# Keeping a spiking layer's spikes by step instead of by time

## The chip, the cores and the metric

The kernel runs on all eight cores of one Trainium2 chip. Each core has one batch row; the cores exchange nothing. A core has five engines that run at the same time, each in its own order: TensorE (PE, with its weight loads listed as PEld), VectorE (DVE), ScalarE (ACT), GpSimd (POOL) and SyncE (SP, which here only starts transfers). They wait for each other through semaphores. The metric is the device time in microseconds (us) of the slowest core. The profile is that of one execution, on its slowest core.

## The reference, cut to what matters

The reference applies four blocks to x of shape (8, 512, 128), each with a layer norm in front and a residual sum: a linear attention with a convolution, a mixture of 8 experts (top 2), a spiking block, and the same mixture again. The change lies in the spiking block, in its feed-forward layer (FFN):

```
def lif_step(v, x_t):
    v = v + (x_t - v) * 0.5
    s = (v - 1.0 >= 0)          # the spike
    v = v * (1.0 - s)           # reset
    return v, s

h1 = einsum('btd,fd->btf', x1, W1) + b1      # 128 -> 512 features
s1 = lif_scan(h1)                            # lif_step along t, 512 steps
h2 = einsum('btf,df->btd', s1, W2) + b2      # 512 -> 128
ffn_out = lif_scan(h2)
out = layernorm(x1 + ffn_out, ln2_g, ln2_b)
```

The spike of a step depends on all steps before it, so the layer is a chain of 512 steps.

## The kernel before, in words

A core holds its 512 tokens as two halves of 256, A and B. Features lie on the 128 partitions; the FFN's 512 features are four chunks ("columns", `FCH = 4`) of 128. Every stage is written out by hand per engine: what an engine does first is the order of its statements, and there is no planner.

**Guess and proof.** The chain of 512 steps is not run one by one. For each half, `segments` cuts the 256 steps into 16 segments of 16 (`LONG = 16`) and runs all 16 side by side, each after 26 warm-up steps from zero. One DVE instruction then makes one step of all segments and all four columns (128x64). The membrane values so guessed lie in `f_guess` by step: column, then step within the segment (r, 16), then segment (s, 32 for both halves). So the 16 segments of a half at the same step are adjacent, and two neighbouring times of a segment are 32 fp32 elements apart. The guess is then used, and proved behind it:

- `ffn_spikes` (DVE, L1340) compares the guess with the threshold and writes the spikes, 0 or 1 in bf16, to `f_spike`, in order of time.
- `lif2` (PE, L565) multiplies them with the second layer's weights, split into three bf16 parts: 4 columns x 3 parts = 12 matmuls of 256 columns.
- `ffn_keep` (ACT, L815) makes of each spike the factor 0.5 or 0 in `f_keep`, in order of time, two columns an instruction. These go into the exact scan.
- `ffn_check` (DVE, L1347) runs that scan, one instruction a column, and then compares in one instruction (L1360) the spikes that the exact values give with `f_spike`. The outcome, `mismatch`, is 0 or 1.
- `count_ffn` (PE, L512) sums the mismatches over partitions; ACT reads the sum. Only where it isn't zero, the branch `prove_behind` on POOL (L954, with `run`, L917) does the half again, step by step.
- `fill_out` (ACT, L822) takes the second layer's product to `d_in`; `out_check` (DVE, L1364) runs the output layer's scan on it, keeps its spikes and compares them.

**The order around the change.** Half A: on DVE the spikes follow the last steps of A's segments; then stand two steps of half B's segments, the four scans with one step of B after each (`meanwhile`, L1024), the comparison, nine more steps of B, and `out_check(A)`. Then come the layer norm of A and the features of the second mixture's first unit (A2). PE has in order the matmuls of `lif2`, the four of `count_ffn`, nine fillers (`keep_warm`, L322: matmuls whose result is not used), the last count and the tokens.

Half B is laid into the mixture of A2 (PE L651, ACT L845, DVE L1456). DVE makes B's spikes after the gate product of expert 3, and scans, comparison and `out_check(B)` after that of expert 4. ACT makes `f_keep` after expert 4's second silu, and `d_in` after weighing expert 3. PE runs `lif2(B)` after the up products of expert 4, and `counts_and_g(B)` (L606: count, six fillers, last count, tokens) after those of expert 5. Up products of expert 6 stand behind it.

The functions that the diff touches and their callers:

Of the kernel before, what the change touches and what calls it, by code (L numbers as in the profile page):

```python
# [26 lines left out]
def build_program(nc, dram):  # L27
    fp32 = mybir.dt.float32
    fp32r = mybir.dt.float32r
    bf16 = mybir.dt.bfloat16  # L30
    u32 = mybir.dt.uint32
    i32 = mybir.dt.int32
    ALU = mybir.AluOpType
    ACT = mybir.ActivationFunctionType
# [3 lines left out]
    N, C = dram["x"].shape  # L38
    P = 128
# [6 lines left out]
    FCH = F // P  # L46
# [3 lines left out]
    V_TH, DECAY, HALF = 1.0, 0.9, 0.5  # L50
# [4 lines left out]
    HT, HN = TILES // HALVES, N // HALVES  # L55
# [3 lines left out]
    SHORT, LONG = 8, 16  # L59
# [6 lines left out]
    with ctx:  # L66
        def sb(name, shape, dt=fp32):
            return ctx.enter_context(nc.sbuf_tensor(name, shape, dt))

        def sem(name):  # L70
            return ctx.enter_context(nc.semaphore(name))
# [24 lines left out]
        lif2_part = sb("lif2_part", [P, 3, FCH, C], bf16)  # L96
# [53 lines left out]
        f_u = experts_f[:, 0:FCH]  # L150
        f_guess = experts_f[:, FCH:2 * FCH].rearrange("p c (r s) -> p c r s", r=LONG)
# [6 lines left out]
        F_LEAD = -(-WARM_F // LONG)  # L158
        f_steps = sb("f_steps", [P, FCH, LONG, F_LEAD + N // LONG])
        f_keep = sb("f_keep", [P, FCH, N + 1], bf16)  # L160
        f_spike = sb("f_spike", [P, FCH, N], bf16)
        d_in = sb("d_in", [P, 1, N])
        d_u = sb("d_u", [P, 1, N])
        d_keep = sb("d_keep", [P, 1, N + 1], bf16)
# [2 lines left out]
        ffn = Layer(BEHIND, f_in, 0, f_u, f_keep, f_spike, WARM_F)  # L167
# [3 lines left out]
        mismatch = sb("mismatch", [P, FCH + 1, HN], bf16)  # L171
# [22 lines left out]
        def bank(name):  # L194
# [18 lines left out]
        s = namedtuple("Signals", signals)(*[sem(n) for n in signals])  # L213
# [5 lines left out]
        of_half = [namedtuple("HalfSignals", half_signals)(*[sem(f"{n}_{h}") for n in half_signals])  # L219
                   for h in range(HALVES)]  # L220
# [24 lines left out]
        def lif2_bank(h):  # L245

            return side0 if h == B else side1
# [19 lines left out]
        def span(h):  # L267
            return slice(h * HN, (h + 1) * HN)

        def part(t, h):  # L270
            return t[:, h * HT:(h + 1) * HT]

        def tokens(t):
            return t.rearrange("(j p) c -> p j c", p=P)
# [8 lines left out]
        @block.sync  # L283
        def _(sp):
            sp.dma_start(x_tok[:], tokens(dram["x"])).then_inc(s.x_loaded, 16)
            sp.dma_start(consts[:], dram["consts"]).then_inc(s.consts_loaded, 16)
            sp.dma_start(attn_w[:], dram["attn_w"]).then_inc(s.attn_w_loaded, 16)
            sp.dma_start(rows[:], dram["rows"].partition_broadcast(P)).then_inc(s.rows_loaded, 16)
            for g in range(GROUPS):
                sp.dma_start(experts_f[:, group(g)], dram["experts"][g]).then_inc(experts_loaded[g], 16)  # L290
            sp.dma_start(gate_f[:], dram["gate"]).then_inc(s.gate_loaded, 16)
            sp.dma_start(down_w[:], dram["down"]).then_inc(s.down_loaded, 16)
            sp.dma_start(rkvo_w[:], dram["rkvo"]).then_inc(s.lif_w_loaded, 16)
            sp.dma_start(lif1_w[:], dram["lif_w1"]).then_inc(s.lif_w_loaded, 16)
            sp.dma_start(lif2_f[:], dram["lif_w2"]).then_inc(s.lif_w_loaded, 16)
            for u in (A2, B2):
                if u in ASIDE:
                    sp.wait_ge(s.sum_copied, 2)
                else:
                    sp.wait_ge(s.weighed, (u.no + 1) * E)  # L300
                sp.dma_start(part(tokens(dram["out"]), u.half), part(moe_out[1], u.half)).then_inc(s.out_stored, 16)
            sp.wait_ge(s.out_stored, 16 * HALVES)
# [5 lines left out]
        def _(pe):  # L308
            mm, transpose = nc.tensor.matmul, nc.tensor.transpose
# [255 lines left out]
            def lif2(h, done):  # L565

                for k in range(FCH):
                    for p in range(3):
                        last = mm(lif2_bank(h)[:, 0:HN], lif2_part[:, 2 - p, k], f_spike[:, k, span(h)],
                                  start=(k == 0 and p == 0), stop=(k == FCH - 1 and p == 2))  # L570
                last.then_inc(done, 1)

            def ffn_out(h):
                to = of_half[h]
                pe.wait_ge(to.spiked, 1)
                if h == A:
                    pe.wait_ge(s.lif2_split, 1)
                    pe.wait_ge(of_half[B].x1n_done, 1)
                else:
                    pe.wait_ge(of_half[A].lo_done, MOES)  # L580
                lif2(h, to.lif2_ps)
# [79 lines left out]
        def _(act):  # L661
            activation = nc.scalar.activation
# [151 lines left out]

            def ffn_keep(h):  # L815

                act.wait_ge(of_half[h].spiked, 1)
                for k in range(0, FCH, 2):
                    activation(f_keep[:, k:k + 2, h * HN + 1:(h + 1) * HN + 1], f_spike[:, k:k + 2, span(h)], ACT.Copy,
                               scale=-HALF, bias=HALF).then_inc(of_half[h].kept, 1)  # L820

            def fill_out(h, done):  # L822
                activation(d_in[:, 0, span(h)], lif2_bank(h)[:, 0:HN], ACT.Identity, scale=HALF, bias=half_b2[:, 0:1]).then_inc(done, 1)
# [27 lines left out]
        def _(pool):  # L851
            st = Steps(pool, s.pool_steps)
            g = nc.gpsimd
# [32 lines left out]
            for j in ALL:  # L886
                last = g.tensor_tensor(x_plus_b[:, j], x_tok[:, j], proj_b, ALU.add)
# [29 lines left out]
            def run(layer, h, scale):  # L917

                n, start = layer.u.shape[1], h * HN
                u_now, kept = redo_u[:, 0:n].unsqueeze(2), redo_kept[:, 0:n].unsqueeze(2)  # L920

                def keep():
                    g.tensor_scalar(kept, u_now, V_TH, HALF, ALU.is_lt, ALU.mult)
                    pool.drain()
                    g.tensor_tensor(kept, kept, u_now, ALU.mult)
                    pool.drain()

                if h == A:
                    g.memset(redo_kept[:, 0:n], 0.0)
                    pool.drain()  # L930
                else:
                    g.tensor_copy(u_now, layer.u[:, :, start - 1:start])
                    pool.drain()
                    keep()
                with pool.Fori(0, HN) as t:
                    g.tensor_tensor(u_now, kept, layer.x[:, :, bass.ds(t + (layer.lead + start), 1)], ALU.add)
                    pool.drain()
                    g.tensor_copy(layer.u[:, :, bass.ds(t + start, 1)], u_now)
                    keep()
                end = start + HN  # L940
                g.tensor_scalar(layer.keep[:, :, end:end + 1], layer.u[:, :, end - 1:end], V_TH, HALF, ALU.is_lt, ALU.mult)
                g.tensor_scalar(layer.spike[:, :, span(h)], layer.u[:, :, span(h)], V_TH, scale, ALU.is_ge, ALU.mult)
                pool.drain()


# [64 lines left out]
        def _(dve):  # L1010
            st = Steps(dve, s.dve_steps)
            chains = [Steps(dve, to.chain) for to in of_half]
            v = nc.vector
# [10 lines left out]
            def meanwhile(steps=1):  # L1024

                for chain in running:
                    go_on(chain, steps)
# [243 lines left out]
            def scan(layer, h, c):  # L1271
                start = layer.u[:, c, HN - 1:HN] if h else 0.0
                first = layer.lead + h * HN
                return v.tensor_tensor_scan(layer.u[:, c, span(h)], layer.keep[:, c, span(h)],  # L1274
                                            layer.x[:, c, first:first + HN], start, ALU.mult, ALU.add)
# [17 lines left out]
            def count_room(layer, h):  # L1293

                if check_no(layer.check, h):
                    dve.wait_ge(s.wrong_ps, check_no(layer.check, h))
# [42 lines left out]

            def ffn_spikes(h):  # L1340

                count = HN // LONG
                v.tensor_scalar(f_spike[:, :, span(h)].rearrange("p c (s r) -> p c s r", r=LONG),
                                f_guess[:, :, :, h * count:(h + 1) * count].rearrange("p c r s -> p c s r"),
                                V_TH, None, ALU.is_ge).then_inc(of_half[h].spiked, 1)

            def ffn_check(h, between=nothing):  # L1347
                between()
                if h == B:

                    dve.wait_ge(of_half[A].proved, ffn.check + 1)
                meanwhile(2)
                dve.wait_ge(of_half[h].f_filled, 2 * FCH)
                for c in range(FCH):
                    dve.wait_ge(of_half[h].kept, c // 2 + 1)
                    ins = st.did(scan(ffn, h, c))
                    meanwhile()
                st.settle(ins)
                count_room(ffn, h)
                v.scalar_tensor_tensor(mismatch[:, 0:FCH], f_u[:, :, span(h)], V_TH, f_spike[:, :, span(h)],  # L1360
                                       ALU.is_ge, ALU.not_equal).then_inc(of_half[h].wrong_found, 1)
                meanwhile()

            def out_check(h):  # L1364
# [148 lines left out]
```

## Time and profile before

| | |
|---|---|
| time, median of 3 runs | 190.35 us (190.22 to 190.37) |
| profiled execution | 190.37 us, span of its slowest core 188.6 us |
| cores | 186.9 to 188.6 us |
| PE | 158.7 us busy, 84% of the span |
| DVE | 151.4 us, 80% |
| ACT | 65.5 us, 35% |
| POOL | 27.7 us, 15% |
| chain that ended last, by engine | PE 48%, DVE 42%, issue 4%, ACT 2%, POOL 2% |

The span runs from the first to the last instruction of a core. A busy share is a mean over stages that are limited by different things; the chain that ended last says which engine the next piece of work waited for. "Granted clock" is the TensorE clock that the chip granted in a stretch, as a share of full speed (2.4 GHz): 0.50 is the level of 1.2 GHz. The start and duration that a timeline gives include what overlaps with the instruction in front, so neighbours can overlap by up to some 0.1 us.

### The profile page before, as it was taken

What the parts mean: (1) busy time and instruction counts of PE and PEld (TensorE: products, weight loads), DVE (VectorE), ACT (ScalarE), POOL (GpSimd) and SP (SyncE); (2) the same over time, 40 slices, a digit from 0 to 9 for tenths busy, and PEclk for the clock granted to TensorE, in tenths of its full rate; (3) what the DMA queues carried; (4) which work ended last, traced back from release to release, by engine and by line L of the source; (5) the groups of instructions that cost most, each with busy time, mean ns of one, the idle gap of its engine ahead of it and who ended that gap; (6) DMA issues with size and microseconds to landing.
All of it is one profiled execution on the core that took longest, in us unless ns stands there. A gap on an engine that the chain in (4) does not pass through costs nothing.

```text
span 188.6 us, 3252 instructions; the slowest of 8 cores (186.9 to 188.6 us)
## 1 busy us (share of the span) xinstructions
PE 158.7 (84%) x1037; PEld 122.6 (65%) x1037; DVE 151.4 (80%) x632; ACT 65.5 (35%) x182; POOL 27.7 (15%) x58
## 2 busy tenths in 40 slices
PE   7999979999899999776029883599689999999994
PEld 2666749999799995433003451334379987899993
DVE  1596977766779998998999989999997896637663
ACT  4168325232555441406100026200135542453330
POOL 4244750530200002030000110001100001200000
PEclk9999999999999999999856998559999999999999
DMA  5999100000000000000000000000000000000000
GB/s 95 196 355 327 48 0 2 0 5 0 0 3 2 0 0 3 0 3 0 0 0 0 2 3 0 0 0 0 0 2 5 0 0 5 0 28 3 2 0 28
DMA packets 2818, 5.27 MB, mean 28 GB/s; under 512 B 368, under 2 KB 1648, under 8 KB 2672
## 3 DMA queue, kind: packets, MB, share of 16 engines
q1 hardware_dynamic: 2800, 5.06, 9.7%
q8 instruction: 8, 0.13, 0.3%
q14 instruction: 10, 0.08, 0.1%
HBM read 4.80 MB, written 0.26 MB: 27 GB/s over the span
## 4 chain that ended last, share of the span: by engine, by line
PE 48%; DVE 42%; issue 4%; ACT 2%; POOL 2%; POOLq 0%; DVEq 0%
PE down_bank L434 13%; DVE seg_v L1248 8%; DVE warm_u L1238 5%; PE up_a L313 3%; PE up_b L313 3%; PE up_b L314 3%; PE up_b L315 3%; PE up_a L314 3%; PE up_a L315 3%; PE side L457 3%; PE down_bank L325 2%; DVE experts_lo L1056 2%; DVE experts_f L1238 2%; DVE rkv_u L1274 2%; DVE hidden L1167 2%
## 5 line engine op out<-in xcount | busy, mean ns | idle before, releaser
L325 PE MATMUL down_bank<-warmer 128*128 128x512 bf16 x128 | 36.8, 435 | 11.2 <-DVE rkv_u L1238 9.9
L434 PE MATMUL down_bank<-down_w,hidden 128*128 128x128 f32 x240 | 32.1, 277 | 0.7 <-DVE hidden L1167 0.4
L325 PEld LDWEIGHTS down_bank<-warmer 128*128 128x128 bf16 x128 | 13.3, 108 | 27.9 <-DVE rkv_u L1238 10.3
L434 PEld LDWEIGHTS down_bank<-down_w,hidden 128*128 128x128 f32 x240 | 29.4, 191 | 1.3 <-issue 1.1
L1248 DVE SCALAR_TENSOR_TENSOR seg_v<-warm_u 128x64 f32<-128x64 f32 (+2 forms) x106 | 21.0, 214 | 0.9
L715 ACT ACTIVATE silu<-up_a 128x256 f32<-128x256 f32 x32 | 12.3, 385 | 24.0 <-PE up_a L315 19.1
L313 PE MATMUL up_a<-x_hi,experts_lo 128*128 128x256 f32 x56 | 18.8, 336 | 1.1 <-DVE hidden L1167 1.1
L313 PE MATMUL up_b<-x_hi,experts_lo 128*128 128x256 f32 x64 | 18.4, 288 | 0.0
L315 PE MATMUL up_b<-x_lo,experts_hi 128*128 128x256 f32 x64 | 18.0, 281 | 0.0
L314 PE MATMUL up_b<-x_hi,experts_hi 128*128 128x256 f32 x64 | 18.0, 281 | 0.0
L1167 DVE TENSOR_TENSOR hidden<-silu,up_a 128x256 f32<-128x256 f32 x32 | 13.3, 417 | 4.8 <-ACT silu L715 4.7
L1167 DVE TENSOR_TENSOR hidden<-silu,up_b 128x256 f32<-128x256 f32 x32 | 13.4, 418 | 4.4 <-ACT silu L715 4.4
L314 PE MATMUL up_a<-x_hi,experts_hi 128*128 128x256 f32 x56 | 15.7, 281 | 0.0
L315 PE MATMUL up_a<-x_lo,experts_hi 128*128 128x256 f32 x56 | 15.7, 281 | 0.0
L715 ACT ACTIVATE silu<-up_b 128x256 f32<-128x256 f32 x32 | 12.3, 384 | 9.3 <-PE up_b L315 8.5
L744 ACT ACTIVATE weighted<-down_bank,comb 128x128 f32<-128x128 f32 x30 | 9.4, 364 | 12.0 <-PE down_bank L434 12.0
L313 PEld LDWEIGHTS up_b<-x_hi,experts_lo 128*128 128x128 f32 x64 | 12.1, 189 | 0.3 <-DVE hidden L1167 0.2
L314 PEld LDWEIGHTS up_b<-x_hi,experts_hi 128*128 128x128 f32 x64 | 12.1, 189 | 0.0
L315 PEld LDWEIGHTS up_b<-x_lo,experts_hi 128*128 128x128 f32 x64 | 12.0, 188 | 0.0
L313 PEld LDWEIGHTS up_a<-x_hi,experts_lo 128*128 128x128 f32 x56 | 10.6, 189 | 2.1 <-DVE hidden L1167 1.4
L1238 DVE SCALAR_TENSOR_TENSOR warm_u<-seg_v,f_steps 128x64 f32<-128x64 f32 x50 | 11.1, 222 | 0.5
L1238 DVE SCALAR_TENSOR_TENSOR warm_u<-seg_v,rkv_in 128x32 f32<-128x32 f32 (+2 forms) x51 | 11.1, 245 | 0.3
(235 smaller groups left out, 300.5 us busy)
## 6 DMA issues: line engine op xcount, KB each, us to landing
experts_f<-in_experts SPq DMA_DIRECT2D x4, 512.0 KB, 10.0
down_w<-in_down SPq DMA_DIRECT2D x1, 1024.0 KB, 11.3
x_tok<-in_x SPq DMA_DIRECT2D x1, 256.0 KB, 3.1
attn_w<-in_attn_w SPq DMA_DIRECT2D x1, 256.0 KB, 5.0
rkvo_w<-in_rkvo SPq DMA_DIRECT2D x1, 256.0 KB, 10.7
lif_w<-in_lif_w SPq DMA_DIRECT2D x1, 256.0 KB, 10.9
lif_f<-in_lif_w SPq DMA_DIRECT2D x1, 256.0 KB, 11.4
out_x<-moe_out SPq DMA_DIRECT2D x2, 128.0 KB, 1.9
```

The lines of the kernel that those rows point to most:

```text
L313: mm(out, w_lo, m_hi, start=True, stop=False)
L314: mm(out, w_hi, m_hi, start=False, stop=False)
L315: return mm(out, w_hi, m_lo, start=False, stop=True)
L325: mm(bank[:], warmer[:, 0:P], warmer[:], start=True, stop=True)
L434: last = mm(down_bank[:, at * C:(at + 1) * C], hidden[:, e % 2, c, j * P:(j + 1) * P], down_w[:, e, c], start=(c == 0), stop=(c == CHUNKS ...
L457: mm(where, ident, flat(weighted[:, e % 2]), start=False, stop=(e == weighed_aside(u) - 1))\
L715: activation(silu[:, c, span(u.half)], up_banks[c][0][:, 0:HN], ACT.Silu).then_inc(s.silu_done, 1)
L744: last = activation(weighted[:, e % 2, at], down_bank[:, at * C:(at + 1) * C], ACT.Copy, scale=comb[:, j, e:e + 1])
L1056: v.tensor_tensor(experts_lo[:, group(n)], experts_f[:, group(n)], experts_hi[:, group(n)].bitcast(fp32), ALU.subtract).then_inc(s.dve_lo_ ...
L1167: v.tensor_tensor(hidden[:, e % 2, c, span(u.half)], silu[:, c, span(u.half)], up_banks[c][1][:, 0:HN], ALU.mult).then_inc(s.gated, 1)
L1238: done[n] = chain.did(v.scalar_tensor_tensor(u_i, seg_v[h][:, c:d, 0:count], HALF, x_i, ALU.mult, ALU.add))
L1248: done[n] = chain.did(v.scalar_tensor_tensor(seg_v[h][:, c:d, 0:count], u_i, V_TH, u_i, ALU.is_lt, ALU.mult))
```

## The change

`f_spike` keeps its size but gets the order of `f_guess`: column, step, segment. Four things follow from it. The spikes are written in two instructions of two columns, both sides now read and written in runs of 16, with a signal after each. `ffn_keep` waits for each part by itself and reads the spikes in order of time, with a step of 32 elements. `lif2` reads them so as well and waits for the second part ahead of column 2. The comparison reads them so too and is written column by column, four instructions instead of one. The branch on POOL writes the new order. `f_keep`, `f_u` and `mismatch` stay in order of time.

```diff
-        f_spike = sb("f_spike", [P, FCH, N], bf16)
+        f_spike = sb("f_spike", [P, FCH, LONG, N // LONG], bf16)
...
+        def by_step(t, h):
+            return t[:, :, :, h * (HN // LONG):(h + 1) * (HN // LONG)]
+
+        def in_time(t, h):
+
+            return by_step(t, h).rearrange("p c r s -> p c s r")
+
+        def segmented(t):
+            return t.rearrange("p c (s r) -> p c s r", r=LONG)
...
             def lif2(h, done):
 
                 for k in range(FCH):
+                    if k == 2:
+                        pe.wait_ge(of_half[h].spiked, 2)
                     for p in range(3):
-                        last = mm(lif2_bank(h)[:, 0:HN], lif2_part[:, 2 - p, k], f_spike[:, k, span(h)],
+                        last = mm(lif2_bank(h)[:, 0:HN], lif2_part[:, 2 - p, k], in_time(f_spike, h)[:, k],
...
-                act.wait_ge(of_half[h].spiked, 1)
                 for k in range(0, FCH, 2):
-                    activation(f_keep[:, k:k + 2, h * HN + 1:(h + 1) * HN + 1], f_spike[:, k:k + 2, span(h)], ACT.Copy,
-                               scale=-HALF, bias=HALF).then_inc(of_half[h].kept, 1)
+                    act.wait_ge(of_half[h].spiked, k // 2 + 1)
+                    activation(segmented(f_keep[:, k:k + 2, h * HN + 1:(h + 1) * HN + 1]), in_time(f_spike, h)[:, k:k + 2],
+                               ACT.Copy, scale=-HALF, bias=HALF).then_inc(of_half[h].kept, 1)
...
-                g.tensor_scalar(layer.spike[:, :, span(h)], layer.u[:, :, span(h)], V_TH, scale, ALU.is_ge, ALU.mult)
+                if layer is ffn:
+                    g.tensor_scalar(in_time(f_spike, h), segmented(layer.u[:, :, span(h)]), V_TH, scale, ALU.is_ge, ALU.mult)
+                else:
+                    g.tensor_scalar(layer.spike[:, :, span(h)], layer.u[:, :, span(h)], V_TH, scale, ALU.is_ge, ALU.mult)
...
-                count = HN // LONG
-                v.tensor_scalar(f_spike[:, :, span(h)].rearrange("p c (s r) -> p c s r", r=LONG),
-                                f_guess[:, :, :, h * count:(h + 1) * count].rearrange("p c r s -> p c s r"),
-                                V_TH, None, ALU.is_ge).then_inc(of_half[h].spiked, 1)
+                for c in range(0, FCH, 2):
+                    v.tensor_scalar(by_step(f_spike, h)[:, c:c + 2], by_step(f_guess, h)[:, c:c + 2], V_TH, None, ALU.is_ge)\
+                        .then_inc(of_half[h].spiked, 1)
...
-                v.scalar_tensor_tensor(mismatch[:, 0:FCH], f_u[:, :, span(h)], V_TH, f_spike[:, :, span(h)],
-                                       ALU.is_ge, ALU.not_equal).then_inc(of_half[h].wrong_found, 1)
+                for c in range(FCH):
+                    ins = v.scalar_tensor_tensor(segmented(mismatch[:, c:c + 1])[:, 0], segmented(f_u[:, c:c + 1, span(h)])[:, 0],
+                                                 V_TH, in_time(f_spike, h)[:, c], ALU.is_ge, ALU.not_equal)
+                ins.then_inc(of_half[h].wrong_found, 1)
```

## Rows read from the trace of the kernel before

**Rows 1.** Chain of waits, 116 to 157 us: start us, us, what.

```profile
116.23 1.03 DVE f_spike L1343
...
120.98 1.14 DVE mismatch L1360
...
124.34 0.60 DVE d_u L1370
...
134.70 0.44 PE side L319 x2
...
149.29 1.33 PE side L569 x12
...
156.62 0.20 PE side L505
```

**Rows 2.** Stretches: us, busy us of PE, PEld, DVE, ACT, POOL, then granted clock.

```profile
117.00:120.20 3.20, 2.74 (x12) 1.65 (x12) 2.78 (x10) 1.26 (x3) 0.00 (x0) 0.50 0.00 0
...
150.60:154.60 4.00, 4.00 (x33) 3.63 (x31) 3.97 (x6) 1.96 (x7) 0.00 (x0) 1.00 0.00 0
154.60:157.40 2.80, 2.80 (x17) 1.48 (x17) 2.31 (x7) 0.78 (x4) 0.00 (x0) 1.00 0.00 0
```

**Rows 3.** Timeline of DVE, first half: start us, us, engine line op, idle before.

```profile
116.15 1.10 DVE L1343 TENSOR_SCALAR f_spike<-experts_f 128x1024 bf16<-128x1024 f32 x1
...
117.41 0.22 DVE L1248 SCALAR_TENSOR_TENSOR seg_v<-warm_u 128x64 f32<-128x64 f32 x1
118.02 0.69 DVE L1274 TENSOR_TENSOR_SCAN experts_f<-f_keep,f_in 128x256 f32<-128x256 bf16 x1 [0.38 <-ACT f_keep L819]
...
120.89 1.22 DVE L1360 SCALAR_TENSOR_TENSOR mismatch<-experts_f,f_spike 128x1024 bf16<-128x1024 f32 x1
122.04 0.22 DVE L1238 SCALAR_TENSOR_TENSOR warm_u<-seg_v,f_steps 128x64 f32<-128x64 f32 x1
```

**Rows 4.** Timeline of DVE, second half.

```profile
150.01 2.68 DVE L1274 TENSOR_TENSOR_SCAN experts_f<-f_keep,experts_f,f_in 128x256 f32<-128x256 bf16 x4 [0.19 <-ACT f_keep L819]
152.73 1.22 DVE L1360 SCALAR_TENSOR_TENSOR mismatch<-experts_f,f_spike 128x1024 bf16<-128x1024 f32 x1
...
156.17 0.29 DVE L1305 TENSOR_TENSOR mismatch<-d_keep,d_spike 128x256 bf16<-128x256 bf16 x1
```

**Rows 5.** DVE instructions by form: count, busy us, mean ns, idle before.

```profile
L1238 DVE SCALAR_TENSOR_TENSOR warm_u<-seg_v,f_steps 128x64 f32<-128x64 f32 x50 | 11.1, 222 | 0.5
...
L1238 DVE SCALAR_TENSOR_TENSOR warm_u<-seg_v,rkv_in 128x64 f32<-128x64 f32 x17 | 4.7, 276 | 0.0
...
L1301 DVE TENSOR_SCALAR rkv_spike<-rkv_u 128x768 bf16<-128x768 f32 x2 | 1.4, 693 | 0.0
...
L1329 DVE SCALAR_TENSOR_TENSOR conv<-rkv_spike,h_state 128x256 f32<-128x256 bf16 x2 | 0.9, 426 | 0.0
...
L1301 DVE TENSOR_SCALAR d_spike<-d_u 128x256 bf16<-128x256 f32 x2 | 0.6, 295 | 0.0
```

**Rows 6.** Timeline of ACT, both halves.

```profile
120.09 0.47 ACT L823 ACTIVATE d_in<-side,half_b 128x256 f32<-128x256 f32 x1 [1.65 <-PE side L569]
...
148.97 0.38 ACT L715 ACTIVATE silu<-up_b 128x256 f32<-128x256 f32 x1 [0.32 <-PE up_b L315]
149.25 1.14 ACT L819 ACTIVATE f_keep<-f_spike 128x512 bf16<-128x512 bf16 x2
...
152.07 0.48 ACT L823 ACTIVATE d_in<-side,half_b 128x256 f32<-128x256 f32 x1
```

**Rows 7.** ACT instructions by form.

```profile
L667 ACT ACTIVATE experts_hi<-experts_f 128x1024 fp32r<-128x1024 f32 x4 | 4.1, 1060 | 0.0
L819 ACT ACTIVATE f_keep<-f_spike 128x512 bf16<-128x512 bf16 x4 | 2.3, 622 | 1.7 <-DVE f_spike L1343 1.7
L808 ACT ACTIVATE f_steps<-up_a,half_b 128x256 f32<-128x256 f32 x4 | 1.8, 478 | 1.6 <-PE up_a L562 1.6
...
L812 ACT ACTIVATE f_in<-up_a,half_b 128x256 f32<-128x256 f32 x4 | 1.7, 471 | 0.0
```

## The prediction, made before the changed kernel was run

> **What bounds the kernel now.** The page's busy shares come first: PE 84%, DVE 80%, so neither alone sets the time and the stage has to be found. The page's chain by engine says the same (PE 48%, DVE 42%). The chain of waits in order of time, read only where the changed lines stand, separates two places [rows 1]. Half A's spikes, keep and comparison (116 to 121 us) lie on the chain and are followed on it by DVE work until features of the second mixture start on PE at 134.70: here DVE sets the end. Half B's second-layer matmuls (149.29) and the small count (156.62) lie on the chain as PE pieces: there PE sets the end. The busy time by stretch confirms it [rows 2]: in 150.6 to 157.4 PE is busy for all of both stretches at granted clock 1.00 (the 2.4 GHz level), in 117.0 to 120.2 it runs the twelve matmuls at 0.50 (1.2 GHz), and POOL does nothing in any of the three, so the repair branch that the diff also edits isn't run. The DVE timeline of the halves [rows 3, 4] and the ACT timeline then give the places, and the lists by form the prices.
>
> **The change part by part.**
>
> *Price of an element on DVE, packed and with a stride* [rows 3, 5]. The comparison of 1024 elements takes 1.22 us, an instruction of the same kind on 256 packed elements 426 ns: (1224 - 426) / 768 = 1.04 ns an element and 160 ns fixed. The instruction behind the comparison starts 1.15 us after it, so some 75 ns of the fixed part is overlapped, and 86 ns an instruction remains. The same operation on 64 elements is 222 ns with a packed second operand and 276 ns where that operand (rkv_in) is read with a step of 8 fp32: 54 / 64 = 0.84 ns an element more. A single-operand comparison takes 295 ns for one column of 256 and 693 ns for three; that fits two streams side by side, 128 and 512 elements long: (693 - 295) / 384 = 1.04 ns, 162 ns fixed. The old spike instruction reads with a step of 32 fp32, 512 elements a stream: (1100 - 162) / 512 = 1.83 ns, 0.80 above packed. Two different strided rows agree, so I take 1.83 ns for an element read with a stride, 1.76 times the packed price.
>
> *Spikes (DVE).* One instruction of 1.10 us becomes two, each two columns read and written in runs of 16: 162 + 256 x 1.04 = 429 ns. The first part is there 0.67 us earlier (1.10 - 0.43); the second starts some 0.35 us behind the first and ends near 116.93.
>
> *Keep (ACT).* Its wait is now for one part, so it can start 0.67 us earlier in half A. But it reads 512 bf16 elements with a step of 32 elements (64 bytes). ACT's packed price is (1060 - 622) / 512 = 0.855 ns [rows 7]. No row has ACT reading this memory with a stride. Lower end: nothing, as the fill that reads its bank with a step of 16 takes 478 ns beside 471 ns for the packed one [rows 7]. Upper end: DVE's 0.80 ns on each, 0.41 us. I take DVE's ratio, 0.855 x 0.76 x 512 = 0.33 us for each of the two, because the memory read is the same as in DVE's rows and the fill's source is another one.
>
> *Second-layer matmuls (PE).* Twelve matmuls of 256 columns with the same stride. In half B they take 1.33 us at full clock, 111 ns each [rows 1]. No matmul here streams with a stride. Lower end nothing; DVE's ratio gives 12 x 84 ns = 1.0 us; DVE's added 0.80 ns a column gives 12 x 205 ns = 2.5 us; DVE's whole 1.83 ns a column gives 12 x 469 - 1330 = 4.3 us. I take the ratio, 1.0 us. In half A any of these is covered: the matmuls start 0.67 us earlier, d_in is written at 120.56 [rows 6] and first read at 124.34 [rows 1], a cover of 3.8 us and more; at the half clock a matmul already takes 228 ns. The new wait for the second part costs nothing: six matmuls of chunks 0 and 1 stand ahead of it in half A, and in half B both parts are done before PE comes there.
>
> *Comparison (DVE).* One instruction of 1.15 us to the next becomes four, each reading 256 spikes with the stride: 4 x (86 + 256 x 1.83) = 2.22 us, so +1.07 us. Were the stride free it would be 4 x (86 + 266) = 1.41 us, +0.26. I take +1.07: the row with rkv_in is the same operation with the same operand strided. Behind it on DVE in order stand the steps of the other half's chain and the output layer's scan; PE's count of mismatches waits for it too.
>
> **A rule that speaks against it.** The row of rkv_in against f_steps (276 against 222 ns) shows that a stride costs DVE time [rows 5]. The Trainium skill, Advanced Engine Details and Errata, section SBUF Cachelines, says that accesses which stay within a 16-byte line run at full rate and that a new line at every access is penalised; it is stated of the memory as such. By that rule keep and the matmuls would pay as well as DVE, as in my forecast and the second rival; read as a rule for DVE alone the sum would be the third rival's.
>
> **The sum.** Half A, DVE path: scans start 0.67 us earlier less 0.33 us of slower keep; the two chain steps ahead of them move up with the second spike part and end near 117.34, in time. The second keep half has 1.4 us of scans as cover. The last scan, and with it the comparison, is 0.34 us earlier, the comparison 1.07 us longer: +0.73 us. Everything behind is in DVE's order or waits for it until 134.70, so it stays.
>
> Half B: the faster spikes gain nothing, since keep stands on ACT behind a silu that ends at 149.35 [rows 6]; if that cover went, it would be a gain of up to 0.5 us. First scan +0.33 (the trace has it waiting for keep [rows 4]), comparison +1.07, so the output check, which now ends at 156.46 [rows 4], ends 1.40 us later. PE's six fillers keep it busy up to the last count at 156.62 [rows 1, 2], a margin of about 0.1 us; from there PE waits for DVE: +1.3 us. PE's own +1.0 lies within it. DVE's gate products behind the check move by the same 1.4 us and are wanted by PE only behind that count. d_in of half B, written at 152.55 [rows 6] and now 1.0 later, is still ahead of the scan that reads it, at 152.73 + 1.15 + 1.4.
>
> Total 0.73 + 1.3 = +2.0 us. The profiled execution took 190.37 us (span 188.6 and 1.8 around it), the median of the runs is 190.35: the sum can stand on either, **192.4 us**.
>
> **The rivals.**
>
> 1. *Not slower.* Two-byte elements with a 64-byte step stream as packed ones, on DVE, ACT and PE. The place is half A's scan start: -0.67 + 0.26 = -0.41 us; half B +0.26 - 0.1 = +0.16; together 190.1 us. It decides from the point where the four comparisons cost less than 0.67 + 1.15 us together. For it: the fill on ACT, which pays nothing for its step. Against it: both strided DVE rows.
> 2. *PE is the bound in half B.* Each strided column costs 0.80 ns more: 2.5 us in a stretch in which PE has no gap [rows 2], which swallows DVE's 1.4. 0.73 + 2.5 = 3.2, 193.6 us; at 1.83 ns a column 0.73 + 4.3 = 5.0, 195.4 us. For it: nothing hides PE time there. Against it: no row shows that a stream on PE pays at all.
> 3. *Only DVE pays.* ACT and PE stream at their packed price: -0.67 + 1.07 = +0.40 in half A, 1.07 - 0.1 = 0.97 in half B, 1.4 us, 191.7 us. For it: the fill on ACT again.
>
> **How the numbers follow.** The forecast (192.4, own range 191.9 to 192.9) 0.42; only DVE pays 0.24; PE the bound 0.18, three quarters of it near 193.6; not slower 0.10; 0.06 for what I don't see. The range 191.5 to 193.7 holds the forecast, the third rival and the lower form of the second, 0.80. About 0.2% (0.4 us) is what a measurement can tell from no change. Rival 1 at 190.1 is within it, but could pass it if keep comes a little earlier still: faster 0.06, same 0.08, slower 0.86.
>
> **What would show it.** Spikes: two instructions of some 0.43 us in place of 1.10. Keep: 0.95 us each against 0.62; 0.62 speaks for rival 3. Comparison: four of about 0.63 us against one of 1.22; 0.43 us each speaks for rival 1. Matmuls of half B: 195 ns apart against 111; 316 ns or more speaks for rival 2, 111 for rival 3. In half A the output layer's first scan should come 0.7 us later than 124.34, with PE waiting for DVE; in half B the gap on PE should open between the fillers and the last count. The prediction is wrong if PE's twelve matmuls end the stretch in half B, or if the comparison's columns run at the packed price.

## The result and the profile after

The changed kernel takes 196.75 us (median of 4 runs, 196.19 to 197.23), the kernel before 190.36 us beside it: a ratio of 1.0319, 95% interval 1.0286 to 1.0353. It is slower by 6.4 us. The forecast was 192.4, its range 191.5 to 193.7: the direction was right, the size far too small. Ratios are of runs in the chip's fast state; the one slow run, 205.02 us of the kernel called pairs below with one die at granted clocks of 0.80 to 0.84, stays out of its ratio.

The profiled execution took 196.94 us, its slowest core's span is 195.1 us. That is core 3, as before, so times can be set side by side. First the PE timeline of the changed kernel, where it answers [rows 1] (columns as in the timelines of before; the changed kernel's lines stand 10 to 16 further down):

```profile
115.95 5.32 PE L581 MATMUL side<-f_spike,lif_part 128*128 128x256 bf16 x12 [2.59 <-DVE f_spike L1358]
...
134.63 0.44 PE L329 MATMUL side<-consts,resn 128*128 128x128 f32 x2 [1.81 <-DVE resn L1058]
...
149.55 5.32 PE L581 MATMUL side<-f_spike,lif_part 128*128 128x256 bf16 x12
154.69 1.89 PE L444 MATMUL down_bank<-down_w,hidden 128*128 128x128 f32 x8
...
161.19 0.60 PE L515 MATMUL side<-mismatch,ones_b 128*1 128x256 bf16 x4
...
163.12 0.27 PE L515 MATMUL side<-mismatch,ones_b 128*1 128x256 bf16 x1
```

The same places in the kernel before:

```profile
149.13 1.49 PE L569 MATMUL side<-f_spike,lif_part 128*128 128x256 bf16 x12
150.46 1.06 PE L434 MATMUL down_bank<-down_w,hidden 128*128 128x128 f32 x8
...
154.62 0.60 PE L505 MATMUL side<-mismatch,ones_b 128*1 128x256 bf16 x4
```

There are two things to see. The twelve second-layer matmuls of half B hold PE from 149.55 to 154.69, 5.14 us or 428 ns each, where they took 1.33 us (149.13 to 150.46). And from there to the count (161.19) it is 6.50 us, where the same packed matmuls took 4.16 (150.46 to 154.62). The busy time by stretch, core 3 of the changed kernel, says why (columns as in [rows 2]):

```profile
149.50:154.70 5.20, 5.20 (x15) 1.59 (x14) 4.25 (x9) 2.18 (x3) 0.00 (x0) 0.83 0.00 0
154.70:161.20 6.50, 6.50 (x34) 5.98 (x33) 4.02 (x9) 2.10 (x7) 0.00 (x0) 0.61 0.00 0
161.20:164.00 2.80, 2.80 (x18) 1.48 (x18) 0.00 (x0) 0.75 (x4) 0.00 (x0) 1.00 0.02 6
```

PE's record is busy throughout, yet the granted clock falls during the strided matmuls and is 0.61 on average behind them: most of that stretch ran at the 1.2 GHz level. Core 1 of the same execution had no fall, and there the same work takes 4.2 us:

```profile
148.60:153.80 5.20, 5.20 (x15) 1.50 (x14) 4.26 (x9) 2.22 (x3) 0.00 (x0) 1.00 0.00 0
153.80:158.00 4.20, 4.20 (x33) 3.79 (x31) 2.87 (x7) 1.96 (x7) 0.00 (x0) 1.00 0.00 0
```

The DVE timeline of the changed kernel, core 3, where it answers [rows 3, 4]:

```profile
115.47 0.75 DVE L1358 TENSOR_SCALAR f_spike<-experts_f 128x512 bf16<-128x512 f32 x2
...
117.10 0.69 DVE L1289 TENSOR_TENSOR_SCAN experts_f<-f_keep,f_in 128x256 f32<-128x256 bf16 x1 [0.48 <-ACT f_keep L831]
...
119.98 2.08 DVE L1375 SCALAR_TENSOR_TENSOR mismatch<-experts_f,f_spike 128x256 bf16<-128x256 f32 x4
121.98 0.22 DVE L1253 SCALAR_TENSOR_TENSOR warm_u<-seg_v,f_steps 128x64 f32<-128x64 f32 x1
...
124.18 0.68 DVE L1386 TENSOR_TENSOR_SCAN d_u<-all_half,d_in 128x256 f32<-128x256 f32 x1
...
157.64 0.75 DVE L1386 TENSOR_TENSOR_SCAN d_u<-all_half,d_u,d_in 128x256 f32<-128x256 f32 x1 [1.97 <-ACT d_in L835]
```

In half A the first scan stands 1.63 us behind the start of the spikes (before 1.87), the comparison holds DVE for 2.00 us (before 1.15), and the features of the second mixture come 19.16 us behind the spikes (134.63 - 115.47; before 134.70 - 116.15 = 18.55). In half B DVE, not PE, now waits: the last row's scan stood 1.97 us for d_in, which comes out of the slow matmuls. It waits on core 1 too, where the clock did not fall, so the matmuls' own price already makes d_in late:

```profile
155.97 0.75 DVE L1386 TENSOR_TENSOR_SCAN d_u<-all_half,d_u,d_in 128x256 f32<-128x256 f32 x1 [1.16 <-ACT d_in L835]
```

So on core 3: half A +0.61; the twelve matmuls +3.81 (5.14 - 1.33); the packed matmuls behind them +2.34 (6.50 - 4.16). Two terms are probably not the change's, though no run tests that: the spikes of half A begin 0.68 us earlier (on the slowest cores of the other kernels of this study, which do the same work up to there, they begin between 115.4 and 116.4), and between 134.63 and 149.55 it is 0.49 us longer, at a granted clock that dips between 135 and 141 us (0.72 on this core). Four of the changed kernel's cores dip there, and one of the kernel before, core 7. -0.68 + 0.61 + 0.49 + 3.81 + 2.34 = 6.57, and the spans differ by 6.5.

### The profile page after: what moved, and what is told of

It is laid out like the page before. It is cut to its first block, busy times and chain, and to the rows that moved or that the text cites. A ratio compares the mean times of both kernels' runs of the same rounds, so it can differ in the third digit from the quotient of the medians.

```text
span 195.1 us, 3260 instructions; the slowest of 8 cores (192.0 to 195.1 us)
## 1 busy us (share of the span) xinstructions
PE 167.5 (86%) x1037; PEld 125.7 (64%) x1037; DVE 152.4 (78%) x640; ACT 67.4 (35%) x182; POOL 28.3 (14%) x58
## 4 chain that ended last, share of the span: by engine, by line
PE 51%; DVE 38%; issue 4%; ACT 3%; POOL 2%; POOLq 0%; DVEq 0%
PE down_bank L444 13%; DVE seg_v L1263 8%; DVE warm_u L1253 5%; PE down_bank L335 4%; PE up_a L323 3%; PE up_b L323 3%; PE up_b L324 3%; PE up_a L325 3%; PE up_a L324 3%; PE up_b L325 3%; PE side L467 3%; PE side L581 3%; DVE experts_lo L1071 2%; DVE experts_f L1253 2%; DVE rkv_u L1289 2%
## 5 line engine op out<-in xcount | busy, mean ns | idle before, releaser
L335 PE MATMUL down_bank<-warmer 128*128 128x512 bf16 x128 | 36.2, 428 | 11.2 <-DVE rkv_u L1253 9.9
L444 PE MATMUL down_bank<-down_w,hidden 128*128 128x128 f32 x240 | 32.9, 281 | 0.7 <-DVE hidden L1182 0.4
L444 PEld LDWEIGHTS down_bank<-down_w,hidden 128*128 128x128 f32 x240 | 30.4, 196 | 1.7 <-issue 1.0
L323 PE MATMUL up_a<-x_hi,experts_lo 128*128 128x256 f32 x56 | 19.4, 347 | 0.6 <-DVE hidden L1182 0.6
L324 PE MATMUL up_b<-x_hi,experts_hi 128*128 128x256 f32 x64 | 18.6, 290 | 0.0
L581 PE MATMUL side<-f_spike,lif_part 128*128 128x256 bf16 x24 | 10.6, 606 | 2.6 <-DVE f_spike L1358 2.6
L323 PEld LDWEIGHTS up_b<-x_hi,experts_lo 128*128 128x128 f32 x64 | 12.7, 198 | 0.1
L325 PEld LDWEIGHTS up_b<-x_lo,experts_hi 128*128 128x128 f32 x64 | 12.6, 198 | 0.0
L323 PEld LDWEIGHTS up_a<-x_hi,experts_lo 128*128 128x128 f32 x56 | 11.2, 199 | 1.5 <-DVE hidden L1182 0.7
L324 PEld LDWEIGHTS up_a<-x_hi,experts_hi 128*128 128x128 f32 x56 | 11.2, 200 | 0.3
```

What stands on the lines that cost most here:

```text
L323: mm(out, w_lo, m_hi, start=True, stop=False)
L324: mm(out, w_hi, m_hi, start=False, stop=False)
L325: return mm(out, w_hi, m_lo, start=False, stop=True)
L335: mm(bank[:], warmer[:, 0:P], warmer[:], start=True, stop=True)
L444: last = mm(down_bank[:, at * C:(at + 1) * C], hidden[:, e % 2, c, j * P:(j + 1) * P], down_w[:, e, c], start=(c == 0), stop=(c == CHUNKS ...
L581: last = mm(lif2_bank(h)[:, 0:HN], lif2_part[:, 2 - p, k], in_time(f_spike, h)[:, k], start=(k == 0 and p == 0), stop=(k == FCH - 1 and p ...
```

## The experiments

Theory after the result: a strided read costs the same time on every engine, per line (16 adjacent bytes of a partition) and not in proportion to the engine's pace; the matmuls of half B pay it in full, and the granted clock falls with them because the array is fed thinly (a matmul every 428 ns instead of every 111). Rivals: keep and comparison make the loss; the clock falls for the delay itself; the price grows with the step.

**PE packed, the rest as changed.**

```diff
-  lif2_part[:, 2 - p, k], in_time(f_spike, h)[:, k],
+  lif2_part[:, 2 - p, k], by_step(f_spike, h)[:, k],
...
-  activation(d_in[:, 0, span(h)], lif2_bank(h)[:, 0:HN], ...
+  activation(d_in[:, 0, span(h)].rearrange("p (s r) -> p s r", r=LONG),
+             lif2_bank(h)[:, 0:HN].rearrange("p (r s) -> p s r", r=LONG), ...
```

> The changed kernel, but the second-layer matmuls read the spikes in runs of 16 (by step), so that their product stands by step in its bank, and ACT puts it in order of time when it fills d_in. Keep and comparison still read with the stride. Theory (the strided stream on PE makes most of the loss, by itself and by the granted clock that falls behind it): twelve matmuls of half B back near 1.3 us, granted clock 1.00 from 141 to 164 us, and what is left is DVE's and ACT's part, some +0.6 us in half A and +1.2 in half B: 192.2 us. Rival (keep and comparison make most of it): it stays above 195 us. Second rival (the clock falls wherever DVE's part makes PE wait): 192.2 plus up to 2.3 us, with a granted clock under 1.00 behind half B's matmuls.

Measured 192.29 us, ratio 1.0102 (1.0081 to 1.0122). Its PE timeline:

```profile
149.82 1.48 PE L581 MATMUL side<-f_spike,lif_part 128*128 128x256 bf16 x12
...
156.04 0.60 PE L515 MATMUL side<-mismatch,ones_b 128*1 128x256 bf16 x4 [0.66 <-DVE mismatch L1376]
...
158.54 0.27 PE L515 MATMUL side<-mismatch,ones_b 128*1 128x256 bf16 x1 [0.51 <-DVE mismatch L1321]
```

PE now waits twice for DVE. From the matmuls to the last count it is 8.72 us, before 7.42 (149.13 to 156.55): +1.30. The granted clock is 1.00 on all cores from 141 to 165 us. The first rival falls: all of the change but PE's stride, keep and comparison in it, costs some 2.0 us, not 6.4. So does the thought that PE's waits for DVE alone bring the clock down.

**PE's stride alone, on the kernel before.**

```diff
-  f_spike[:, k, span(h)],
+  f_spike[:, k, span(h)].rearrange("p (s r) -> p r s", r=LONG),
```

with the same edit of d_in's fill. The step is 16 elements here, 32 bytes, not 64.

> The kernel before, with only one thing changed: the second-layer matmuls read the time-ordered spikes with a step of 16 bf16 elements (32 bytes), the product is put back in order when d_in is filled. Theory: half A hides it; half B pays some 3.8 us for the twelve matmuls (0.43 us each against 0.11) and on most cores up to 2.3 us more for the clock: 194.2 to 196.6 us. Rival (PE's price comes from the larger step of 64 bytes, or from keep and comparison): under 192 us.

Measured 196.47 us, ratio 1.0326 (1.0306 to 1.0346): PE's stride alone costs 6.2 us. All eight cores show the fall; the slowest by stretch:

```profile
148.80:154.40 5.60, 5.60 (x16) 1.68 (x15) 4.40 (x7) 1.36 (x3) 0.00 (x0) 0.80 0.00 0
154.40:160.70 6.30, 6.30 (x34) 5.79 (x33) 3.05 (x7) 2.11 (x7) 0.00 (x0) 0.64 0.00 0
```

This 6.2 us and the 2.0 of the run ahead are more than 6.4 together, because in half B DVE's 1.3 lies beside PE's, and because the matmuls with this step take 0.4 us longer than the changed kernel's (148.89 to 154.40, 5.51 against 5.14).

**The same delay with packed matmuls.**

```diff
+                    keep_warm(18, lif2_bank(h))
                 lif2(h, to.lif2_ps)      # half B only, kernel before
```

> The kernel before, with 18 filler matmuls of 512 packed columns (3.84 us at full clock) ahead of half B's second-layer matmuls: the same delay on PE in the same place, but with a dense stream. Theory (the clock falls because the strided matmuls stream thinly): +3.8 us and no fall, 194.2 us, granted clock 1.00 from 141 to 162 us on every core. Rival (the clock falls for the delay or for the length of the stretch): granted clock 0.50 for some 5 us behind the fillers and 195.5 to 196.5 us.

Measured 195.09 us, ratio 1.0257 (1.0236 to 1.0278). The granted clock stays 1.00 on every core behind the fillers:

```profile
149.20:153.10 3.90, 3.90 (x20) 1.78 (x19) 3.39 (x7) 1.30 (x3) 0.00 (x0) 1.00 0.00 0
153.10:158.60 5.50, 5.50 (x45) 4.96 (x43) 2.82 (x5) 1.97 (x7) 0.00 (x0) 1.00 0.01 3
```

So a delay of this length in that place does not bring the clock down. Where it fell in half B, strided matmuls were holding PE. The time rose by 4.8 us and not by 3.9: the longest span is 192.7 (+4.1), and some 0.7 us lie outside the span, between 2.2 and 2.8 us in its runs against 1.8. What that is stays open.

**Half B's strided matmuls in two groups, on the changed kernel.**

```diff
-  (4, 1): lambda: ffn_out(B),
+  (4, 1): lambda: ffn_out(B),                            # now chunks 0 and 1
+  4: lambda: lif2(B, of_half[B].lif2_ps, range(2, 4)),   # chunks 2 and 3
```

> The changed kernel, with half B's strided matmuls in two groups of six: chunks 0 and 1 where all twelve stood, chunks 2 and 3 behind the down products of expert 3 and the sum that follows them. The strided time is the same 5.2 us, in two stretches of 2.6 us with 1.6 us of packed matmuls between. Theory (the clock falls behind a long thin stream): fewer cores fall, or for a shorter time, and 0 to 2.3 us come back: 194.4 to 196.7 us with granted clock nearer 1.00 behind them. Rival (the clock answers to the sum of thin work in the stretch): 196.5 us or more, with the same fall.

Measured 194.92 us, ratio 1.0236 (1.0215 to 1.0257), 1.8 us less than the changed kernel with exactly its strided work. No core falls during or behind the matmuls; core 4 by stretch:

```profile
150.00:152.60 2.60, 2.60 (x9) 0.81 (x8) 1.71 (x3) 2.13 (x3) 0.00 (x0) 1.00 0.00 0
...
153.90:156.50 2.60, 2.60 (x8) 0.79 (x7) 2.18 (x5) 0.40 (x2) 0.00 (x0) 1.00 0.00 0
156.50:161.40 4.90, 4.74 (x33) 3.33 (x32) 3.05 (x7) 1.76 (x5) 0.00 (x0) 1.00 0.00 0
```

From the first strided matmul to the count it is 9.33 us here:

```profile
150.00 2.74 PE L581 MATMUL side<-f_spike,lif_part 128*128 128x256 bf16 x6
...
159.33 0.60 PE L515 MATMUL side<-mismatch,ones_b 128*1 128x256 bf16 x4
```

That is what core 1 of the changed kernel takes, without the fall (148.69 to 158.02); core 3, with it, takes 11.64. The clock's share of the loss is thereby measured by itself: 2.3 us on core 3, 1.8 us in the time of the slowest core. The matmuls' own price remains. So a thin stream alone does not bring the clock down either: the same twelve matmuls in two groups, with packed ones between, did not, and in one group they did on six cores of eight. What sets two cores apart stays open.

**The prices of a step.** Behind the last work of the kernel before stand twelve matmuls of 512 columns for each step, on DVE and ACT single instructions of 256 elements:

```diff
+            for _ in range(12):
+                mm(bank[:], warmer[:, 0:P], warmer[:].rearrange("p (s r) -> p r s", r=8), start=True, stop=True)
...   # r = 1, 2, 4, 8, 16, 32, 1; likewise on DVE and ACT
```

> The kernel before, with measurements behind its last work: on PE 12 matmuls of 512 columns each with steps of 1, 2, 4, 8, 16, 32 and again 1 bf16 elements; on DVE the comparison of two operands with these steps on the bf16 one, the comparison of one operand with these steps (fp32) on what it reads, then on what it writes (bf16); on ACT a copy with the steps on what it reads, then on what it writes. Time longer by the 84 matmuls (some 40 us). Theory (a stream that changes its 16-byte line at each element is slow): PE 0.42 ns a column up to a step of 4 and about 1.67 ns from 8 on, at either clock; DVE 1.83 ns an element read from a step of 4 fp32 or 8 bf16 on; ACT 1.7 ns. Rival (the price grows with the step): each doubling costs more, up to 1.67 ns only at 32. Of strided writes the theory has no price; if they are free, spikes could be written in order of time from a packed read.

It took 235.05 us. The PE timeline, steps 1, 2, 4, 8, 16, 32 and 1 again (of the first twelve one is missing in the trace):

```profile
185.64 2.54 PE L660 MATMUL up_a<-warmer 128*128 128x512 bf16 x11
188.01 2.87 PE L662 MATMUL up_a<-warmer 128*128 128x512 bf16 x12
190.72 5.58 PE L664 MATMUL up_a<-warmer 128*128 128x512 bf16 x12
196.13 10.98 PE L666 MATMUL up_a<-warmer 128*128 128x512 bf16 x12
206.93 11.19 PE L668 MATMUL up_a<-warmer 128*128 128x512 bf16 x12
217.94 10.46 PE L670 MATMUL up_a<-warmer 128*128 128x512 bf16 x12
228.22 4.79 PE L672 MATMUL up_a<-warmer 128*128 128x512 bf16 x12
```

From start to start: step 2 takes 2.71 / 12 = 226 ns a matmul, step 4 451, step 8 900, steps 16 and 32 918 and 857. From step 2 on the price doubles until each column lies in a line of its own (8 bf16 are 16 bytes) and is then level: 1.67 to 1.79 ns a column. Step 4, two columns a line, costs 0.88 ns a column, again 1.76 ns a line. The rival (it grows with the step) falls. The expectation missed at step 4: it had the packed price up to there. By stretch the granted clock is 1.00 up to step 4, 0.60 with step 8 and 0.50 with steps 16 and 32, and the last packed twelve still run at 400 ns each. So the clock falls under the strided stream and is low for those who come behind, but the strided pace itself does not depend on it: in the changed kernel twelve matmuls took 5.33 us at 0.50 (half A, core 6) and 5.32 at 1.00 (half B, core 1).

DVE, comparison of two operands with steps 1, 2, 4, 8, 16, 32 on the bf16 one, then, from L1495, of one fp32 operand with steps 1, 2, 4, and one that writes bf16 with step 16:

```profile
186.03 0.42 DVE L1489 SCALAR_TENSOR_TENSOR f_spike<-x_raw,warmer 128x256 bf16<-128x256 f32 x1
...
186.69 0.42 DVE L1491 SCALAR_TENSOR_TENSOR f_spike<-x_raw,warmer 128x256 bf16<-128x256 f32 x1
187.03 0.62 DVE L1492 SCALAR_TENSOR_TENSOR f_spike<-x_raw,warmer 128x256 bf16<-128x256 f32 x1
...
188.62 0.28 DVE L1495 TENSOR_SCALAR f_spike<-x_raw 128x256 bf16<-128x256 f32 x1
188.83 0.29 DVE L1496 TENSOR_SCALAR f_spike<-x_raw 128x256 bf16<-128x256 f32 x1
189.03 0.38 DVE L1497 TENSOR_SCALAR rkv_spike<-x_raw 128x256 bf16<-128x256 f32 x1
...
191.03 0.97 DVE L1504 TENSOR_SCALAR rkv_keep<-x_raw 128x256 bf16<-128x256 f32 x1
```

Two fp32 or two bf16 in a line cost DVE nothing. One in a line costs 0.20 us on 256 elements in the comparison of two operands (0.62 against 0.42), but only 0.10 in that of one (0.38 against 0.28). That is half the price an element; with the prediction's reading, two streams side by side, it is (380 - 162) / 128 = 1.70 ns an element of a stream. ACT's copies, read with steps 4 and 8, then written with step 16:

```profile
184.38 0.43 ACT L866 ACTIVATE mismatch<-warmer 128x256 bf16<-128x256 bf16 x1
184.70 0.66 ACT L867 ACTIVATE mismatch<-warmer 128x256 bf16<-128x256 bf16 x1
...
188.10 1.65 ACT L873 ACTIVATE lif_part<-warmer 128x256 bf16<-128x256 bf16 x1
```

**The spikes in two parts alone, on the kernel before.**

```diff
+                for c in range(0, FCH, 2):
+                    v.tensor_scalar(f_spike[:, c:c + 2, span(h)].rearrange("p c (s r) -> p c s r", r=LONG),
+                                    f_guess[:, c:c + 2, :, h * count:(h + 1) * count].rearrange("p c r s -> p c s r"), ...
```

> The kernel before with one part of the change alone: the spikes made in two instructions of two columns, still read with a step of 32 fp32 and written in order of time; keep and matmuls wait for each part. Theory: the parts cost 0.63 us each (162 + 256 x 1.83 ns), 1.1 us together, so DVE comes some 0.08 us later to the two chain steps, but the first part is there 0.47 us earlier and so is keep; the first scan then waits for the chain steps, not for keep: half A gains 0.3 us, half B nothing: 190.0 us. Rival (the second part's place ahead of the chain steps eats it): 190.25.

Measured 189.95 us, ratio 0.9979 (0.9966 to 0.9992). Its DVE timeline:

```profile
116.43 1.21 DVE L1346 TENSOR_SCALAR f_spike<-experts_f 128x512 bf16<-128x512 f32 x2
...
117.95 0.68 DVE L1276 TENSOR_TENSOR_SCAN experts_f<-f_keep,f_in 128x256 f32<-128x256 bf16 x1
```

The first scan begins 1.52 us behind the start of the spikes against 1.87: 0.35 us earlier, as forecast, and the time is 0.3 us less.

**Pairs: a layout without a long stride.**

```diff
-  f_guess = experts_f[:, FCH:2 * FCH].rearrange("p c (r s) -> p c r s", r=LONG)
+  f_guess = experts_f[:, FCH:2 * FCH].rearrange("p c (q s b) -> p c q s b", q=LONG // 2, b=2)
...
+                for c in range(FCH):
+                    ins = v.tensor_scalar(f_spike[:, c, span(h)].rearrange("p (s q b) -> p s q b", q=LONG // 2, b=2),
+                                          f_guess[:, c, :, h * count:(h + 1) * count].rearrange("p q s b -> p s q b"), ...
```

> The kernel before, with the guess stored so that two neighbouring times of a segment are adjacent (step pair, segment, time within the pair): the chain's instructions then write and read fp32 with a step of 2, and the spikes are taken column by column in order of time with pairs of adjacent reads; f_spike stays in order of time, keep and matmuls wait for it in two parts. Nothing reads or writes with a long stride. Theory (a read is slow when each element lies in another 16-byte line; two fp32 a line keep up with DVE): four spike instructions of 295 ns, some 0.84 us together against 1.02, the first two columns there some 0.6 us earlier, half A's scans 0.5 us earlier, all else as before: 189.7 us against 190.25. Rival (any step on a read costs DVE time): the 31 chain instructions on the guess get dearer by 54 ns each and the spikes stay at 1.83 ns an element: 190.3 to 191.5 us.

Measured 189.78 us, ratio 0.9973 (0.9963 to 0.9983): 0.5 us less than the kernel before. Its DVE timeline:

```profile
116.03 0.89 DVE L1346 TENSOR_SCALAR f_spike<-experts_f 128x256 bf16<-128x256 f32 x4
...
117.28 0.69 DVE L1276 TENSOR_TENSOR_SCAN experts_f<-f_keep,f_in 128x256 f32<-128x256 bf16 x1
...
120.16 1.22 DVE L1365 SCALAR_TENSOR_TENSOR mismatch<-experts_f,f_spike 128x1024 bf16<-128x1024 f32 x1
```

Four spike instructions of 286 ns, the first scan 1.25 us behind their start against 1.87, and the comparison as before. The chain's instructions that write the pairs take 228 ns, before 227: the step of two fp32 is free. It does what the change was after, an earlier first part of the spikes, and gives no reader a long step.

## Why the prediction was wrong, by its steps

- *What bounds the kernel.* Held as read from the kernel before: half A by DVE, half B by PE without a gap. The sum then handed half B to DVE: PE was to wait for it ahead of the last count, +1.3 us, with PE's own +1.0 lying within that. This did not come: on core 3 PE has no gap from 149.55 to 164.00, and DVE waits for it. The prediction had named the matmuls ending that stretch as a sign of being wrong. With no gap on PE, its price came through undiminished.
- *Spikes.* 0.43 us a part forecast, 0.42 measured; nothing gained by it in half B, as forecast.
- *Keep.* Forecast 0.95 us, measured 1.06 (both halves 2.03 and 2.01 for two). The term was right in kind and 0.1 us small: with 622 - 512 x 0.855 = 184 ns fixed it is (1058 - 184) / 512 = 1.71 ns an element, not 1.50.
- *Comparison.* Forecast +1.07, measured +0.85 in half A: 582 ns a column, (582 - 160) / 256 = 1.65 ns an element against 1.83. In half A this and keep miss in opposite directions, so that +0.61 measured stands nearer to +0.73 than the terms do: in part that is luck.
- *Second-layer matmuls: the step that failed.* The term was taken as 1.0 us and measures 3.8. The error is in the choice between the four bounds: DVE's ratio of 1.76 was carried over to an engine with another pace. What carries over is the time. At this step of 64 bytes an element costs 1.65 ns on DVE, 1.71 on ACT and 428 / 256 = 1.67 on PE, whose packed price is 0.43: four times as much, not 1.76 times. The distance of 428 ns is past the 316 that the prediction named as speaking for rival 2. The upper bound, 4.3 us from DVE's whole price a column, was the nearest, and was given a quarter of rival 2's 0.18.
- *Granted clock: no step had it.* It falls behind the strided matmuls on six of eight cores, +2.34 us on the slowest. Rival 2's form at 195.4 has no such term. Nor is d_in in half B still ahead of the scan that reads it, as the prediction said; that comes of the matmuls' price already (1.16 us of waiting on core 1) and grows with the fall (1.97 on core 3).
- *Half A's cover for the matmuls.* Held: 5.3 us instead of 2.7, d_in written at 121.77 and read at 124.18.
- *The sum without PE.* The terms of DVE and ACT, half A +0.73 and half B +1.3, are near what the run with PE packed shows: +0.65 in half A (from the spikes at 115.71 to the features at 134.91, 19.20 against 18.55), +1.30 in half B, 192.29 us. So the forecast's figure is that of a kernel without PE's stride; rival 3, too, had PE free and keep as well, which pays.
- *The rule on lines.* The Trainium skill, Advanced Engine Details and Errata, section SBUF Cachelines, asks for at least two hits on a line for the memory's latency to be absorbed. DVE and ACT agree (with two a line 0.29 us against 0.28 packed; 0.43 against 0.41); PE at full clock does not: with two columns a line a matmul takes 451 ns, with four 226, packed 215 (2.37 / 11). The measurement decides: two are not enough for PE here, four nearly are.

## What to carry to other kernels

Once each element lies in a line of its own, a stride's price is a time per line read, some 1.7 ns here, so it weighs most on the engine that is fastest when packed: ask what the step does to PE before what it does to DVE. Where an order must be changed, change it where it is cheap: in pairs, or in the bank that a matmul writes, which ACT read out of order for nothing here (478 ns against 471). And price a thin stream twice: once for itself, once for the packed work behind it, which here ran at the lower clock on six cores of eight.

## What was not expected of the hardware

A bf16 write with a long step is dearer than any read: with step 16 DVE took 0.97 us for 256 elements against 0.28 packed, ACT 1.65 against 0.41; with step 2 it is 0.32 and 0.50. And PE's busy share doesn't tell a thin stream from a full one: both are 100%, at 428 and 111 ns a matmul. The distance from matmul to matmul shows it; the granted clock may not, as it stayed 1.00 under the thin stream on core 1.
